# Two chains of small matmuls, from column halves of the array to its quarters

**Trace summary.** How to read it: one execution, slowest core, us unless ns; L and a number is a source line. 1 busy time by engine, 2 the same in 40 slices (tenths; PEclk the granted TensorE clock), 3 DMA queues, 4 the chain that set the end, 5 groups by cost and what they waited for, 6 DMA issues and landing times.

```text
span 3180.2 us, 122538 instructions
## 1 busy us (share of the span) xinstructions
PE 2764.8 (87%) x50728; PEld 1929.1 (61%) x50728; DVE 2049.8 (64%) x3858; ACT 2068.1 (65%) x4353; POOL 481.4 (15%) x625
## 2 busy tenths in 40 slices
PE   0089999999999688999898999989998999999886
PEld 0067777777777555664664655646646556566463
DVE  3568888888888624647557557466475574674665
ACT  0067777777777556758658667576586585775764
POOL 3022222222222200001011011010010110100101
PEclk9999999999999899999999999999999999999998
DMA  6822222222222200001010010010010100100001
GB/s 122 140 57 63 63 63 64 66 64 63 63 63 66 88 17 17 13 22 32 4 31 26 9 32 17 18 32 9 26 32 3 32 21 14 32 15 20 21 7 28
DMA packets 146428, 124.83 MB, mean 39 GB/s; under 512 B 106064, under 2 KB 139856, under 8 KB 144336
## 3 DMA queue, kind: packets, MB, share of 16 engines
q1 hardware_dynamic: 137936, 101.19, 14.1%
q0 software_dynamic: 8192, 19.28, 1.9%
HBM read 81.86 MB, written 38.54 MB: 38 GB/s over the span
## 4 chain that ended last, share of the span: by engine, by line
PE 39%; ACT 11%; DVE 10%; issue 4%; DMA 0%; DVEq 0%; POOL 0%; POOLq 0%; ACTq 0%; SPq 0%
PE bank L979 39%; ACT gate_t L869 4%; ACT var_rstd L854 3%; DVE gate_t L1204 2%; DVE ffn_hidden L1240 2%; ACT gate_u L878 2%; DVE gate_u L1200 2%; DVE gated L1214 1%; DVE ffn_y L1236 1%; ACT squares L846 1%; ACT var_rstd L857 1%; ACT mlp_in L834 1%; DVE tokens_front L1229 1%; DVE mixer_tokens L1180 1%; ACT mixer_out L888 1%
## 5 line engine op out<-in xcount | busy, mean ns | idle before, releaser
L815 POOL TENSOR_TENSOR out_chunk<-tokens_tail,ffn_o 128x448 f32<-128x448 f32 x112 | 116.3, 1039 | 1844.1 <-DVE ffn_o L1245 1844.1
L979 PE MATMUL bank<-mlp_in,weights 64*128 64x448 f32 (+1 forms) x672 | 227.9, 597 | 64.5 <-DVE tokens_front L1229 26.0
L625 DVE TENSOR_REDUCE max<-bank 98x16 f32<-98x784 f32 x256 | 248.2, 970 | 42.2 <-PE bank L544 42.2
L628 DVE TENSOR_TENSOR shifted<-bank,max 98x784 f32<-98x784 f32 x256 | 250.0, 976 | 32.8
L979 PEld LDWEIGHTS bank<-forward_twiddles,dft 128*96 128x96 f32 x1600 | 194.7, 165 | 112.0 <-DVE gate_t L1204 61.7
L979 PE MATMUL bank<-forward_twiddles,dft 128*96 128x128 f32 x1600 | 215.9, 278 | 30.5 <-DVE gate_t L1204 21.6
L470 ACT ACTIVATE probsT<-bank 113x392 f32<-113x392 f32 x512 | 229.5, 510 | 16.8 <-PE bank L555 4.5
L869 ACT ACTIVATE gate_t<-bank,weights 96x256 f32<-96x256 f32 (+1 forms) x416 | 207.5, 552 | 46.2 <-PE bank L979 46.2
L1258 DVE SCALAR_TENSOR_TENSOR tokens_tail<-bank,bn_offset_col,tokens_tail 128x490 f32<-128x490 f32 (+1 forms) x112 | 76.4, 683 | 242.5 <-PE bank L979 242.4
L544 PEld LDWEIGHTS bank<-k,q 64*98 64x98 f32 x4096 | 204.1, 163 | 44.0 <-issue 44.0
L979 PE MATMUL bank<-wa,mixer_tokens 128*49 128x96 f32 x4096 | 192.0, 261 | 43.5 <-DVE mixer_tokens L1180 43.5
(11 more groups left out here) (117 smaller groups left out, 5882.0 us busy)
## 6 DMA issues: line engine op xcount, KB each, us to landing
x_stats_in<-x_dram SPq DMA_DIRECT2D x32, 588.0 KB, 9.8
x_group<-x_dram SPq DMA_DIRECT2D x256, 73.5 KB, 2.5
x_residual<-x_dram SPq DMA_DIRECT2D x256, 73.5 KB, 1.9
x_mid<-x_mid_group POOLq DMA_DIRECT2D x256, 73.5 KB, 2.1
xmid_chunk<-x_mid SPq DMA_DIRECT2D x224, 84.0 KB, 2.1
out_dram<-out_chunk SPq DMA_DIRECT2D x224, 84.0 KB, 1.9
forward_twiddles<-twiddles_dram SPq DMA_DIRECT2D x1, 1600.0 KB, 6.6
inverse_twiddles<-twiddles_dram SPq DMA_DIRECT2D x1, 1568.0 KB, 10.4
```

The source lines that it names most:

```text
L625: nc.vector.tensor_reduce(top, src, AX.X, ALU.max).then_inc(mxs.sem, 1)
L628: nc.vector.tensor_tensor(p[0:2 * WT, b, :, :, :, 0:WT].rearrange("p r w s t -> p r (w s) t"), src, top.unsqueeze(3).to_broadcast([2 * WT, ...
L815: nc.gpsimd.tensor_tensor(ob[:, k % 2, :], xb[:, tok], o16[:, k % 2, :], ALU.add)\
L979: return nc.tensor.matmul(dst, lhs, rhs, start=start, stop=stop)
```

**Old kernel.**

| | before |
|---|---|
| time, median of 3 runs | 3184.23 us (3183.32 to 3185.8) |
| the profiled execution | 3181.88 us, span 3180.2 us |
| TensorE busy | 2764.8 us (87%), 50728 matmul records |
| TensorE weight loads busy | 1929.1 us (61%) |
| ScalarE busy | 2068.1 us (65%) |
| VectorE busy | 2049.8 us (64%) |
| `mixer_in` matmul records (128 rows x 49 columns, 96 moving) | 4096 |
| `dft1` matmul records (113 rows x 64 columns, 50 moving) | 6144 |

**Reference program.**

```python
t = t + _L1_attn_ref(_ln_t(t), ...)      # t: [32, 3136, 48]

def _L1_attn_ref(x, w1, ...):            # w1: [96, 48]
    h = jnp.einsum('bnc,hc->bnh', x, w1)
    h = jax.nn.relu(_bn(h, ...))
    X = jnp.fft.fft(h, axis=1, norm='ortho')
    xr = jax.nn.relu(X.real * rd - X.imag * idg + rb)
    xi = jax.nn.relu(X.imag * rd + X.real * idg + ib)
    y = jnp.fft.ifft(xr + 1j * xi, axis=1, norm='ortho').real
    o = jnp.einsum('bnh,ch->bnc', y, w2)
    return _bn(o, ...)
```

**Change tried.**

`mixer_in` and `dft1` now use 64 x 64 quarters of the array, one image in each half of the rows. `mixer_in` takes the weights from 64 rows (49 columns) and streams 48 of the 96 channels; the two halves of the channels go to the two halves of the output partitions, and each image has a bank of its own. `hm` (the mixer's input) is laid out to match: the half of the channels is the partition half, the image an index in the free dimension. `dft1` takes 49 rows x 64 columns of one image and one channel as weights and streams 25 columns, once for cosines and once for sines, which go to the two halves of the output partitions; each half of the channels has a bank of its own. Matmuls double in number, banks are filled in pairs (14 for `mixer_in` instead of 13, 10 for `dft1` as before), and two steps of `idft1` follow each pair of `dft1`.

```diff
+HX = MH // 2
-H_T = tiles_of(NJ, 5)
-A_T = tiles_of(MH, 10)
+H_T = tiles_of(NJ, 10)
+A_T = tiles_of(HX, 10)
...
-A_D = len(A_T) - 4
+A_D = 2 * len(A_T) - 4
...
-            hm = sb("mixer_in", [128, MH, NJ], at=part)
+            hm = sb("mixer_in", [128, 2, HX, NJ], at=part)
...
                     if f is not None:
-                        for n, (s, cnt) in enumerate(H_T):
+                        for n in range(2 * len(H_T)):
+                            b, (s, cnt) = n % 2, H_T[n // 2]
                             act.wait_ge(h_ps.sem, h_ps.done(f, n))
-                            nc.scalar.activation(hm[:, :, s:s + cnt],
-                                                 bank_of["h", n][:, 0:cnt * MH].rearrange("p (n h) -> p h n", h=MH),
+                            nc.scalar.activation(hm[:, b, :, s:s + cnt],
+                                                 bank_of["h", n][:, 0:cnt * HX].rearrange("p (n h) -> p h n", h=HX),
                                                  ACT.Relu).then_inc(h_s.sem, 1)
                     if f is not None:
-                        for n, (s, cnt) in enumerate(A_T[A_D:]):
+                        for n in range(2 * len(A_T) - A_D):
+                            s, cnt = A_T[(A_D + n) // 2]
+                            s += HX * ((A_D + n) % 2)
...
                 def mixer_in(f, n):
 
                     s, cnt = H_T[n]
-                    free("h", n)
+                    for b in range(2):
+                        free("h", 2 * n + b)
+                    for r in range(cnt):
+                        for half in range(2):
+                            for b in range(2):
+                                own = slice(64 * b, 64 * b + 64)
+                                ins = mm(bank_of["h", 2 * n + b][64 * half:64 * half + NA, r * HX:(r + 1) * HX],
+                                         ln[own, s + r, :], wa1[own, b, HX * half:HX * half + HX])
+                                if half and r == cnt - 1:
+                                    ins.then_inc(h_ps.sem, 1)
+
+                def dft1(f, n):
+
+                    s, cnt = A_T[n]
+                    for half in range(2):
+                        free("a", 2 * n + half)
                     for r in range(cnt):
                         for b in range(2):
-                            ins = mm(bank_of["h", n][64 * b:64 * b + NA, r * MH:(r + 1) * MH], ln[:, s + r, :],
-                                     wa1[:, b, :])
-                    ins.then_inc(h_ps.sem, 1)
-
-                def dft1(f, n):
-
-                    s, cnt = A_T[n]
-                    rows = slice(0, 64 + NA)
-                    free("a", n)
-                    for r in range(cnt):
-                        for ri in range(2):
-                            ins = mm(bank_of["a", n][64 * ri:64 * ri + NJ, r * NQ:(r + 1) * NQ],
-                                     hm[rows, s + r, :], c("f1", rows)[:, ri * NQ:(ri + 1) * NQ])
-                    ins.then_inc(a_ps.sem, 1)
+                            for ri in range(2):
+                                for half in range(2):
+                                    rows = slice(64 * half, 64 * half + NA)
+                                    at = r * NQ + K1 * b
+                                    ins = mm(bank_of["a", 2 * n + half][64 * ri:64 * ri + NJ, at:at + K1],
+                                             hm[rows, b, s + r, :], c("f1", rows)[:, ri * K1:(ri + 1) * K1])
+                                    if b and ri and r == cnt - 1:
+                                        ins.then_inc(a_ps.sem, 1)
...
                         if f is not None:
                             dft1(f, n)
-                        if m is not None and n + 2 <= NY:
-                            idft1(m, n + 2)
+                        if m is not None and 2 * n + 2 <= NY:
+                            idft1(m, 2 * n + 2)
+                            if 2 * n + 3 <= NY:
+                                idft1(m, 2 * n + 3)
```

More of the change, by code:

```diff
@@ L72 @@
 P_COLS = dict(wa1=192, wa2=C, fw1=128 * HB, fw2=128 * HB, a1g=MH, a1b=MH, a1m=MH, a1v=MH, a2g=C, a2v=C)
-C_COLS = dict(cen=128, avg=128, pair=128, ident=128, ones=32, qmask=2, kmask=2, f1=2 * NQ, i1=2 * NJ,
+C_COLS = dict(cen=128, avg=128, pair=128, ident=128, ones=32, qmask=2, kmask=2, f1=NQ, i1=2 * NJ,
               padone=1, lneps=1)
@@ L261, in build @@
         ln_s = {ln: step(f"layernorm_ready{ln}", NCH, 1) for ln in "AF"}
-        h_ps = step("mixer_in_product", len(H_T), 1)
-        h_s = step("mixer_in_ready", len(H_T), 1)
-        a_ps = step("dft1_product", len(A_T), 1)
+        h_ps = step("mixer_in_product", 2 * len(H_T), 1)
+        h_s = step("mixer_in_ready", 2 * len(H_T), 1)
+        a_ps = step("dft1_product", 2 * len(A_T), 1)
         a_s = step("dft1_ready", A_D, 1)
-        a2_s = step("dft1_late_ready", len(A_T) - A_D, 1)
+        a2_s = step("dft1_late_ready", 2 * len(A_T) - A_D, 1)
         x_ps = step("dft2_product", NX, 1)
@@ L742, in build @@
             layernorm_tiles("A", "front")
-            side += [("h", n, h_s, n, "front", n % 6) for n in range(len(H_T))]
+            side += [("h", n, h_s, n, "front", n % 6) for n in range(2 * len(H_T))]
             side += [("y", n, c2_s, n, "mid", 5) for n in range(NY) if n % 3 == 2]
-            side += [("a", n) + ((a_s, n) if n < A_D else (a2_s, n - A_D)) + ("front", n % 5) for n in range(len(A_T))]
+            side += [("a", n) + ((a_s, n) if n < A_D else (a2_s, n - A_D)) + ("front", n % 5) for n in range(2 * len(A_T))]
             mid = []
@@ L1294, in body @@
                         residual(m, 0)
-                    for n, (s, cnt) in enumerate(A_T):
+                    for n in range(2 * len(A_T)):
                         if f is not None and n < A_D:
+                            s, cnt = A_T[n // 2]
+                            s += HX * (n % 2)
                             dve.wait_ge(a_ps.sem, a_ps.done(f, n))
@@ L1385, in pack_constants @@
             put("pair", rows, 64 * e, 0.5 * np.eye(C))
-        put("f1", slice(64 * b, 64 * b + NA), K1 * b, np.cos(ang1) * norm)
-        put("f1", slice(64 * b, 64 * b + NA), NQ + K1 * b, -np.sin(ang1) * norm)
+        put("f1", slice(64 * b, 64 * b + NA), 0, np.cos(ang1) * norm)
+        put("f1", slice(64 * b, 64 * b + NA), K1, -np.sin(ang1) * norm)
         put("padone", slice(64 * b + C, 64 * b + C + 1), 0, [[1.0]])
```

**Effect.** New time over old: 1.0731, so slower.

The kernel after the change takes 3416.31 us (3411.43 to 3422.58), against 3184.72 us before: a ratio of 1.0731, 95% interval 1.0718 to 1.0745. It is slower by 7.3%.

The account below looks back on a forecast made before the run. TensorE was taken to set the pace in the mixer product, then ScalarE's evictions; 4.3 us less a round, plus 0.5, minus 0.3, nets 4.1 us in 16 rounds, 66 us: 3118 us predicted, range 3075 to 3192.

Parts of the forecast that it names:

- an array tile takes about 0.9 ns times the larger of its weight and moving columns: Array rate in both changed products: mixer matmuls about 11.2 ns apart in quarters, the transform's 14.6 ns.
- if the weight loads of two row halves follow one another: First transform: 768 loads stay 29.2 ns apart, 11.2 us more a round, about 3363 us; slower overall had chance 0.19.
- the 512 mixer matmuls take 5.8 us, and the clock 1.7 us: Product into the mixer: 512 quarter matmuls about 11.2 ns apart take 5.8 us, plus 1.7 us for the lower clock.
- the transform takes 11.2 us as before: First transform: 768 matmuls of 64 weight columns, 14.6 ns apart, need 11.2 us, unchanged.
- the lower clock costs 1.7 us a round, as before: Product into the mixer: time at 1.2 GHz was put at 1.7 us and kept at 1.7 us after the change.
- the transform starts 10.0 us after the mixer product does instead of 14.3 us: First transform: waits for ScalarE's 14 evictions, which end at 10.0 us; removes 4.3 us a round, 4.1 us net.

**Why the prediction was wrong: the array was sized, its supply of instructions was not.**

The main cause of the 232 us: the change asks for more new instructions than TensorE is given. It takes them in blocks of 127 or 128 matmuls (254 to 256 instructions with their weight loads, one 16 KB packet of the instruction queue). In the changed part of a round the packets come one every 3.6 us or so, and the blocks begin 3.4 to 4.0 us apart, about 28 ns a matmul, however little the array needs. TensorE paused 149 us for instructions in the second part, against 12.5 us before. Behind the pauses the clock goes to 1.2 GHz and stays there for long stretches of the transform in quarters. By the mean granted clock (0.917 of 3409.8 us, 0.982 of 3180.2 us), 566 us instead of 114 us were spent at the lower level.

- *Step: an array tile takes about 0.9 ns times the larger of its weight and moving columns, so the mixer's matmuls come 11.2 ns apart and the transform's 14.6 ns.* This held. At full clock the runs between the pauses show 12.0 and 14.7 ns.
- *Rival: if the weight loads of two row halves follow one another, the time is about 3363 us.* This way, the strongest one named to the other side, gave a time near the measured one by a mechanism that the trace refutes: with loads in turn the transform's matmuls would be 29.2 ns apart, and they come 14.7 ns apart.
- *Step: the 512 mixer matmuls take 5.8 us, and the clock 1.7 us.* The step that failed. The array's time was taken for the stage's time, as if instructions were always there. They were before: matmuls came 41.7 ns apart in the mixer product and 29.2 ns in the transform, slower than the 28 ns of the supply. Halving the work of a matmul and doubling the number crossed that line. With the mixer product alone in quarters it took 12.7 us (12.42 us before) and not 7.5 us, 98 us of the second part were pauses, and the time rose 1.5%.
- *Step: the transform takes 11.2 us as before.* It failed for the same reason, and more dearly. With the transform alone in quarters the time rose by 187 us: transform and inverse transform took 29.7 us, at a mean clock of 0.69, against 19.7 us.
- *Step: the lower clock costs 1.7 us a round, as before.* It failed too. One low stretch of 3.4 us in most rounds, behind the 2.71 us wait for VectorE, became two to four that fill 24 to 34 us of a round.
- *Step: the transform starts 10.0 us after the mixer product does instead of 14.3 us, held by ScalarE's evictions; that removes 4.3 us a round, 4.1 us net, 66 us in all.* It started after 15.7 us, and TensorE waited for those evictions for 0.7 us in the whole kernel. A round grew from 125.9 to 140 us.

What shows that the supply sets the pauses, and not the quarters: a kernel with as many instructions in the mixer product but no quarters (96 moving columns sent as two times 48 on all rows) also pauses after every 128 matmuls, on the same beat of 3.5 us. Its pauses grew by 11 us only, and it is 1.4% slower mostly because its matmuls need more of the array. The strongest sign that the supply costs most of the time: the same quarter matmuls taken from short loops, so that 3.65 MB of instructions are moved instead of 5.13 MB, have 32 us of pauses instead of 149, a clock of 0.959, and lose 93 us instead of 232, although the loops slowed the mixer product by 6.5 us a round. That run changed a second thing, though: the loops set the matmuls further apart, 24.6 ns in the mixer product and 18.3 ns in the transform at full clock, which may have spared the clock too.

The loss can be split by what TensorE did. Of 229.6 us more span, 136.8 us is idle time, all of it pauses for instructions (149.2 against 12.5 us), and 92.8 us is busy time, although the array's work for the mixer product nearly halved. That points to the lower clock. A part of its cost stands outside the changed part of the round: the stages behind it, whose program is the same, took 1.9 us more a round, partly at the lower clock. How much of the 232 us the clock costs in all is not separated by a run, since at the lower clock the transform's matmuls come about 28 ns apart, the supply's own rate, and TensorE hardly pauses.

Open: why the clock falls and stays low in the quarter transform, and how much of that is due to the pauses. In the kernel with the short loops, transforms with less than 0.2 us of pauses ran up to 19 us at full clock, but in four of six such rounds the clock then fell for 6.8 us near their end, and in four other rounds, with 1.1 to 2.3 us of pauses, it was low for 12 to 17 us. In the kernel with only the mixer product in quarters, low stretches of up to 10 us reached into the transform in column halves. So it is not shown that pauses alone bring the clock down. A quarter form without any pause was not reached: loops of two passes, which save four tenths of the two products' instructions, still had 61 us of pauses and were 2.7% slower than before. So it is not measured what the change would give if instructions were there. The 8.9 to 11.7 us of the mixer product in that kernel, against 12.4 us, are the nearest sign that it would be faster.

The Trainium skill says in "Runtime: NRT & Kernel Launch", section "Instruction fetch mechanics", that instructions come in blocks of 16 KiB (256 instructions) and that crossing a boundary is mostly hidden. The block size agrees with this trace (5.13 MB in 313 packets, blocks of 254 to 256 recorded instructions). That it is hidden held before the change, with 12.5 us of such waits, and not after it, with 149 us.

**What to carry to other kernels.**

Before splitting matmuls into smaller tiles, compare the distance between them after the split with the pace of new instructions. Here straight-line code got a weight load and a matmul every 28 ns. The transform stood at 29 ns and had no array time left to win, and the mixer product stood at 41.7 ns, where two matmuls in place of one need 56 ns of supply, however busy TensorE looked. Look at the counts between pauses that end in "issue": equal counts near 128 pairs pointed to the supply here. Fewer and larger matmuls ask for less of it, and so does a loop, if it saves more than its passes cost. A split that halves each matmul and doubles their number wins nothing at that limit, and long stretches at the lower clock can come with the pauses.

**What the runs showed of the hardware.**

- New instructions reached TensorE at about 256 per 3.6 us (64 bytes each, 4.5 GB/s) in the changed part of a round, while before the change the attention's hardware loop ran matmuls 11.4 ns apart and the instruction queue moved nothing between 700 and 740 us.
- Weight loads and matmuls in all four quarters of the array ran side by side: matmuls with 64 weight columns came 14.7 ns apart, those with 49 weight columns 12.0 ns apart, at full clock.
- A short hardware loop of 16 matmul records a pass slowed the mixer product from 12.0 to 24.6 ns a record, 0.2 us a pass, at full clock.
- With pauses of 0.26 to 0.88 us in the mixer product (three rounds of the kernel without quarters) the clock stayed at 0.98 over the kernel. Pauses of 0.7 to 2.0 us in the quarter transform came before a low stretch of 24 us in one round. After 18.9 us of matmuls with hardly a gap (18.82 us busy), most of them in quarters, the clock fell too, for 6.8 us.
